# Column sums of values, GpSimd's addition, and eight buffers of squares in an attention and feed-forward kernel

**Profiler page.** One profiled execution on the slowest core, in us unless ns is written; L12 is line 12 of the kernel. 1 busy time (PEld: TensorE's weight loads), 2 busy tenths in 40 slices (PEclk: granted clock), 3 DMA queues, 4 the chain that ended last, 5 costly groups with the idle time before them and its releaser, 6 DMA issues.

```text
span 590.4 us, 15032 instructions; the slowest of 8 cores (582.5 to 590.4 us)
## 1 busy us (share of the span) xinstructions
PE 532.7 (90%) x5436; PEld 242.3 (41%) x5436; DVE 324.8 (55%) x731; ACT 351.3 (60%) x454; POOL 76.5 (13%) x124
## 2 busy tenths in 40 slices
PE   2989999998899999999899999999899999898533
PEld 0556644443344444343344434344343444344221
DVE  0113456632577667644767487534768645555565
ACT  0210065555556567576677678877869898997012
POOL 9512000422410122120100000000000000000000
PEclk9999999999899999999999999999999899999757
DMA  7999993349730459355302310220004003200201
GB/s 107 156 162 160 196 167 80 91 120 146 185 57 20 126 105 139 67 134 133 59 22 90 92 37 21 93 91 19 13 12 154 21 19 97 77 12 21 81 0 72
DMA packets 32136, 50.93 MB, mean 86 GB/s; under 512 B 11200, under 2 KB 13248, under 8 KB 32064
## 3 DMA queue, kind: packets, MB, share of 16 engines
q0 software_dynamic: 14976, 31.46, 30.2%
q1 hardware_dynamic: 17088, 18.51, 10.1%
HBM read 61.13 MB, written 8.52 MB: 118 GB/s over the span
## 4 chain that ended last, share of the span: by engine, by line
PE 60%; DMA 20%; DVE 6%; issue 5%; SPq 3%; ACT 3%; POOL 1%; DVEq 0%; ACTq 0%; POOLq 0%
PE fb L1051 27%; PE ps L1148 10%; PE ob L1179 8%; DMA zscr<-rz 7%; DMA zg<-rzb 6%; PE zb L1209 6%; DMA slot<-xT 4%; PE ps L1051 4%; DMA rzb<-zscr 3%; ACT u L1266 2%; PE ob L1051 1%; PE ob L1171 1%; SPq L919 1%; PE fb L1120 1%; PE zb L1051 1%
## 5 line engine op out<-in xcount | busy, mean ns | idle before, releaser
L1266 ACT ACTIVATE u<-ps 128x1024 f16<-128x1024 f32 (+2 forms) x288 | 268.6, 976 | 116.0 <-PE ps L1148 114.1
L1179 PE MATMUL ob<-u,vx 128*64 128x256 f16 (+3 forms) x864 | 105.4, 309 | 0.2 <-DVE u L1366 0.2
L1148 PE MATMUL ps<-qT,kT 64*128 64x256 f16 (+3 forms) x864 | 97.5, 304 | 3.6 <-ACT u L1266 3.2
L1051 PE MATMUL fb<-slot,wr 128*64 128x512 f16 x512 | 68.7, 381 | 1.4 <-DVE x L1405 1.4
L1051 PE MATMUL fb<-wo_sb,slot 128*64 128x512 f16 x448 | 64.2, 386 | 4.6 <-POOL slot L986 3.8
L1366 DVE SCALAR_TENSOR_TENSOR u<-u,cst_sb 128x256 f16<-128x256 f16 (+1 forms) x88 | 48.3, 555 | 31.1 <-ACT u L1266 30.4
L1051 PE MATMUL fb<-wf_sb,xqT 128*64 128x512 f16 x464 | 60.9, 381 | 1.8 <-DVE qT L1342 1.4
L1209 PE MATMUL zb<-u,cst_sb 128*1 128x256 f16 (+3 forms) x864 | 61.1, 300 | 1.5 <-DVE rzb L1375 1.5
L1179 PEld LDWEIGHTS ob<-u,vx 128*64 128x64 f16 x864 | 40.6, 109 | 44.6 <-issue 30.7
L1051 PE MATMUL fb<-wv_sb,slot 128*64 128x512 f16 x416 | 52.4, 380 | 0.0
L1279 ACT ACTIVATE junk<-x 128x1024 int8<-128x1024 f32 x32 | 33.8, 1058 | 30.9 <-DVE x L1405 20.7
(11 more groups left out here) (123 smaller groups left out, 547.7 us busy)
## 6 DMA issues: line engine op xcount, KB each, us to landing
x<-x_tok POOLq DMA_DIRECT2D x16, 512.0 KB, 4.5
out<-x SPq DMA_DIRECT2D x16, 512.0 KB, 3.5
rzb<-zscr SPq DMA_DIRECT2D x48, 128.0 KB, 2.9
slot<-xT POOLq DMA_DIRECT2D x16, 256.0 KB, 18.6
wr<-wk POOLq DMA_DIRECT2D x16, 256.0 KB, 8.7
wr<-wq POOLq DMA_DIRECT2D x16, 256.0 KB, 4.4
wk_sb<-wk POOLq DMA_DIRECT2D x8, 256.0 KB, 14.2
wv_sb<-wv POOLq DMA_DIRECT2D x8, 256.0 KB, 33.4
```

The lines of the kernel that those rows point to most:

```text
L1051: m = tensor.matmul(bk[r:r + 64, :], src[:, at + r: at + r + 64], moving, start=start, stop=stop, tile_position=(0, r))
L1148: m = tensor.matmul(pt[:, ab * 512 + col: ab * 512 + col + w], kT[r:r + 64, p * T + kt * 128: p * T + (kt + 1) * 128], qT[r:r + 64, at + q ...
L1179: m = tensor.matmul(ob[r:r + 64, qo:qo + w], vx[:, at:at + 64], u[:, ab * 512 + col: ab * 512 + col + w], start=False, stop=(i == n - 1 an ...
L1266: scalar.activation(dst, src, AF.Square, bias=RSQRT2, scale=RSQRT2).then_inc(s_square, 1)
```

**Old kernel.**

| | before |
|---|---|
| median of 3 runs (range) | 591.91 us (589.35 to 592.74) |
| profiled execution, its own time | 591.96 us |
| its span, slowest core (all cores) | 590.4 us (582.5 to 590.4) |
| busy: PE, DVE, ACT, POOL | 532.7, 324.8, 351.3, 76.5 us |
| PE busy from 60 to 540 us | 462.6 of 480 us |
| ACT busy from 450 to 540 us | 81.3 of 90 us |
| ACT idle before L1266, waiting for PE L1148 | 114.1 us |
| granted clock 548 to 560, 560 to 575, 575 to 590.4 us | 0.77, 0.54, 0.80 |

**Computes.**

```python
q = proj(Wq) * d ** (-0.5); k = proj(Wk); v = proj(Wv)      # 16 heads of 64
s = einsum('bhqd,bhkd->bhqk', q, k)
attn = where(causal, 1.0 + s + 0.5 * s * s, 0.0)            # = 0.5 + 0.5 * (1 + s)**2
z = sum(attn, axis=-1) + 1e-6
y = (einsum('bhqk,bhkd->bhqd', attn, v) / z) @ Wo.T
x = layernorm(x + y)
x_scale = maximum(max|x| per row, 1e-6) / 127;  x_q = round(x / x_scale) as int8
x = layernorm(x + (x_q @ weight_q.T) * x_scale * weight_scale + bias)
```

**Change tried.** The step matmuls are gone. The block sums are now made with the values as weights and a 128x8 matrix of zeros and ones as moving data, so that the sums lie on the partitions on which outputs lie; VectorE keeps a running sum, and GpSimd adds it to the spilled outputs of each group and pair. There are eight buffers `u`, and the sums over keys are made for up to four tiles in a row. The last pair's z is spread by one float32 matmul and inverted on 128 partitions, without DMA. Transposes are cut in two halves of columns, and the statistics of the last two token tiles have fewer steps.

```diff
-NU = 6
+NU = 8
 LOOK = 4
+Z_TILES = 4
...
-        if len(to_sum) > 1 or (to_sum and tiles[to_sum[0]][2] == tiles[to_sum[0]][3] - 1):
+        if len(to_sum) >= Z_TILES or any(tiles[h][2] == tiles[h][3] - 1 for h in to_sum):
             emit_zsums()
...
-        of = to_sum[:1 if i == n - 1 else 2]
+        of = to_sum[:min(Z_TILES, n - i)]
...
-            put("scalar", ready, 0.6 if wide else 0.4, 0, ("spill_a", kk))
+            put("scalar", ready, 0.6 if wide else 0.4, 0, ("spill_a", kk),
+                lambda t: put("gpsimd", max(t, at[("sums", GROUPS[g][0] // 512, kk % NP // 4)]),
+                              1.4 if wide else 0.8, 0, ("add", kk)))
...
+        def add(kk):
...
+            gpsimd.tensor_tensor(ov, ov, vsum[c][:, at:at + n, None].broadcast_to([128, n, 128]),
+                                 ALU.add).then_inc(s_add, 1)
...
         def norm(kk):
...
-            lane.wait_ge(s_spill_a, nth["spill_a", kk])
+            lane.wait_ge(s_add, nth["add", kk])
...
         def block_sums(n, j, c, part):
...
-                m = by_columns(bk, sel, 63 - j, vx[:, kt * VROW + lo: kt * VROW + hi], j == 0, j == end - 1)
-            else:
-                lane.wait_ge(s_sums, nth["sums", c - 1, part])
-                m = by_columns(bk, fold, 0, bs[(c - 1) % 2][:, lo:hi], False, True)
+            for k in range(4):
+                lane.wait_ge(s_values, nth["values", c, k, part])
+                m = by_columns(bk[:, j * 5: j * 5 + 5], vx, (4 * c + k) * VROW + p * VB,
+                               later[:, 3 - k: 8 - k], k == 0, k == 3)
...
             for j in range(NCH):
-                m = tensor.transpose(pt[:, j * 128:(j + 1) * 128], xq[t % 2][:, j * 128:(j + 1) * 128], ident)
+                for r in (0, 64):
+                    m = tensor.transpose(pt[r:r + 64, j * 128:(j + 1) * 128],
+                                         xq[t % 2][:, j * 128 + r: j * 128 + r + 64], ident, tile_position=(0, r))
...
+        def spread_sums(n):
...
+            tensor.matmul(fb[groups[n][1]][:, 0:256], spread_sel[:, :], rzb[o.buffer[NK - 1][0]][:, 0:256],
...
         def outputs(s):
...
-                for r in (0, 64):
-                    tensor.matmul(ob[r:r + 64, 0:nq], bs[c % 2][:, p * VB + r: p * VB + r + 64],
-                                  step[:, q0 % 512: q0 % 512 + nq], start=True, stop=False,
-                                  tile_position=(0, r))
...
         def sums(c, part):
...
-            vector.tensor_copy(dst[:, lo:hi], bk[:, 0:hi - lo]).then_inc(s_sum_hi, 1)
-            lane.wait_ge(s_sum_hi, nth["sums", c, part])
-            vector.tensor_tensor(dst[64:128, lo:hi], bk[64:128, 0:hi - lo], dst[64:128, lo:hi],
-                                 ALU.subtract).then_inc(s_sums, 1)
...
+            vector.scalar_tensor_tensor(dst, bk, 0.5, past.broadcast_to([128, 4, 5]),
+                                        ALU.mult, ALU.add).then_inc(s_sums, 1)
...
+        def last_norm():
+
+            bk = own("B")
+            b, nq = o.buffer[NK - 1][0], width(NK - 1)
+            link(vector.tensor_scalar(rzb[b][:, 0:nq], bk[:, 0:nq], EPS_Z, None, ALU.add))
+            linked()
+            link(vector.reciprocal(rzb[b][:, 0:nq], rzb[b][:, 0:nq]))
...
+            vector.tensor_tensor(place_of(NK - 1), osb[b][:, 0:nq], rzb[b][:, 0:nq], ALU.mult).then_inc(s_norm_v, 1)
...
+        def one_moments1(t):
...
+            link(vector.tensor_scalar(M1(*m), S1a(*m), S1b(*m), INV1024, ALU.add, ALU.mult))
+            linked()
+            link(vector.tensor_scalar(q, M1(*m), M1(*m), -1.0, ALU.mult, ALU.mult))
```

More of the change, by code:

```diff
@@ L37 @@
 UNIT_US = 0.219
+SUM_US = 0.35
 FORM_US = 0.11
@@ L209, in evac @@
         elif kind == "S":
-            put("vector", ready, 1.4, 1, ("sums",) + of, freed)
+            put("vector", ready, 0.25, 1, ("sums",) + of, freed)
         elif kind == "A":
@@ L215, in evac @@
             put("vector", ready, 1.3, 2, ("bias",) + of)
+        elif kind == "B":
+            put("vector", max(ready, at[("add", NK - 1)]), 1.5, 0, ("norm_v", NK - 1),
+                lambda t: (freed(t), at.update({("norm", NK - 1): t})))
         else:
@@ L253, in emit @@
         def emit(self):
-            form("turn" if self.name[0] == "T" else "halves of columns")
+            form("whole" if self.name[0] == "B" else "halves of columns")
             o.add(o.tensor, "fill", self.n, self.i)
-            pe["now"] += 0.5 if self.name[0] == "T" else UNIT_US
+            pe["now"] += {"T": 0.5, "B": 0.5, "S": SUM_US}.get(self.name[0], UNIT_US)
             self.i += 1
@@ L454, in output_ready @@
             return False
+        if i == n - 1 and not there(("sums", GROUPS[g][0] // 512, p // 4)):
+            return False
         if i == 0:
-            if not there(("sums", GROUPS[g][0] // 512, p // 4)):
-                return False
             kk = g * NP + p
@@ L487, in emit_zsums @@
         o.add(o.tensor, "zsums", *of)
-        pe["now"] += UNIT_US
+        pe["now"] += UNIT_US * len(of) / (1 if g == 0 else 2)
         for h in of:
@@ L526, in finish @@
         if which == "a":
-            put("scalar", ready, 0.6 if wide else 0.4, 0, ("spill_a", kk))
+            put("scalar", ready, 0.6 if wide else 0.4, 0, ("spill_a", kk),
+                lambda t: put("gpsimd", max(t, at[("sums", GROUPS[g][0] // 512, kk % NP // 4)]),
+                              1.4 if wide else 0.8, 0, ("add", kk)))
         else:
-            put("vector", ready, 0.72 if wide else 0.45, 0, ("spill_b", kk), gather)
+            put("vector", ready, 0.72 if wide else 0.45, 0, ("spill_b", kk), gather if kk < NK - 1 else None)
     o.buffer, o.zsum_of = {}, {}
@@ L640, in plan @@
             given["p"], given["r"] = 0, 0
+            if g == LAST:
+                put("sync", pe["now"], 1.0, 0, ("load_spread",))
         total = phase_units[g] + POST_UNITS[g]
@@ L679, in plan @@
     usable["n"] = 8
+    posts.insert(0, Job(("B",), 1, lambda: there(("spill_b", NK - 1))))
     while projections or posts or active:
@@ L718, in build_nc @@
     d_biasb = nc.dram_tensor("biasb", [128, D], F32, kind="ExternalInput").ap()
-    d_cst = nc.dram_tensor("cst", [128, 1222], F16, kind="ExternalInput").ap()
+    d_cst = nc.dram_tensor("cst", [128, 398], F16, kind="ExternalInput").ap()
+    d_spread = nc.dram_tensor("spread_sel_in", [128, 128], F32, kind="ExternalInput").ap()
+    d_row = nc.dram_tensor("spread_row_in", [128, 256], F16, kind="ExternalInput").ap()
     d_out = nc.dram_tensor("out", [T, D], F32, kind="ExternalOutput").ap()
@@ L739, in build_nc @@
     slot = [sb(f"slot{i}", NCH * 512, F16) for i in range(3)]
+    ring_at = place[0]
     wr = sb("wr", WRING * D, F16)
+    spread_sel = sb("spread_sel", 128, F32, at=ring_at)
+    spread_row = sb("spread_row", 256, F16, at=ring_at + 512)
     wv = sb("wv_sb", 2 * NCH * 512, F16)
@@ L754, in build_nc @@
     biasb = sb("biasb_sb", D, F32)
-    bs = [sb(f"bs{i}", VROW, F16) for i in range(2)]
-    cst = sb("cst_sb", 1222, F16)
+    vsum = [sb(f"vsum{c}", NP * 5, F32) for c in range(QC)]
+    cst = sb("cst_sb", 398, F16)
     consts = sb("consts", 8, F32)
@@ L762, in build_nc @@
     tri2, ident = cst[:, 0:256], cst[:, 256:384]
-    sel, fold, step = cst[:, 384:576], cst[:, 576:704], cst[:, 704:1216]
+    later = cst[:, 384:392]
     assert place[0] <= nc.sbuf_usable_end, place[0]
     c_eps = consts[:, 1:2]
-    ones = cst[:, 1221:1222]
+    ones = cst[:, 397:398]
     def st(i):
@@ L794, in build_nc @@
     s_keys_a, s_queries_a = sem("keys_a"), sem("queries_a")
-    s_const, s_keys_v, s_queries_v, s_values, s_sums, s_sum_hi, s_mask, s_spill_b = (
-        sem("const"), sem("keys_v"), sem("queries_v"), sem("values"), sem("sums"), sem("sum_hi"),
+    s_const, s_keys_v, s_queries_v, s_values, s_sums, s_mask, s_spill_b = (
+        sem("const"), sem("keys_v"), sem("queries_v"), sem("values"), sem("sums"),
         sem("mask"), sem("spill_b"))
@@ L812, in build_nc @@
     s_ring = sems("l_ring", WRING)
+    s_spread = sem("l_spread")
     s_xl, s_store = sems("l_xl", NX1), sems("store", NX1)
@@ L922, in sync_program @@
                                d_z[b, nq:2 * nq][None, :].broadcast_to([64, nq])).then_inc(s_zb[b], 16)
+            elif item[0] == "load_spread":
+                lane.wait_ge(s_filled, max(filled(*w) for w in o.ring_order))
+                sync.dma_start(spread_sel[:, :], d_spread).then_inc(s_spread, 16)
+                sync.dma_start(spread_row[:, :], d_row).then_inc(s_spread, 16)
             else:
@@ L930, in sync_program, with both @@
         sync.nop()
+    def both(kind, t):
+        return max(nth[kind, t, half] for half in range(2))
     def gpsimd_program(gpsimd):
@@ L979, in load @@
                                  d_xtok[t * 128:(t + 1) * 128, :]).then_inc(s_xl[t % NX1], 16)
+        def add(kk):
+            b, nq, p = o.buffer[kk][0], width(kk), kk % NP
+            q0 = GROUPS[kk // NP][0]
+            c, n = q0 // 512, nq // 128
```

(139 more changed lines are left out.)

24 lines of the change are left out of this document (9 added, 15 removed).

**Forecast.** TensorE was taken to set the end, busy 462.6 of 480 us. Gains of 7.0 + 8 - 4.4 + 4 = 14.6 us, less 2 us, gave 579 us, with 571 to 587 in 8 of 10 cases.

**Outcome.** The edit saved 2.5% of the run time.

The changed kernel took 576.7 us (median of 4 runs, 574.36 to 577.09) against 591.48 us before (median of 4): a ratio of 0.9745, with a 95% interval of 0.9706 to 0.9785, or 14.8 us between the medians. The profiled execution took 576.32 us, its slowest core 574.8 us.

The account below looks back on a forecast made before the run.

Parts of the forecast that it names:

- The removed step matmuls: On TensorE, 24 step pairs of 512 columns and 16 of 256 go, at a 0.22 us pitch: 7.0 us gained.
- Eighty visits fewer to the z sums: On TensorE, half of 160 visits go, each with one change of tile form of about 0.1 us: 8 us gained.
- The narrow block sums: On TensorE, 256 five-column matmuls at 0.05 us (12.8 us) replace 38 wide and fold pairs (8.4 us): 4.4 us lost.
- The tail: At the end, the last key sum stays on chip, its product due by 548 us; with shorter statistics, 4 us gained.
- Two microseconds taken off for ScalarE and GpSimd: ScalarE already busy 81.3 of 90 us late; 40 GpSimd additions delay spills and may slow VectorE: 2 us off the gain.
- The rival that narrow matmuls go at their load records' 110 ns: On TensorE, block sums cost 28.2 us instead of 8.4, eating all gains: about 595 us; chance of slower 0.06.

**Why the prediction was right, and which terms were wrong.**

Forecast were 579 us and a gain of 12.9 us; measured were 576.7 us and 14.8 us. The main cause is the one that was named: TensorE is busy nearly all the time, and 19.9 us of its work between 60 us and the last z sum were taken away (464.2 to 444.4 us, medians of the cores). But two terms of the sum were off by about 8 us each, in opposite ways, and that they cancelled is luck: the total is closer than its terms.

- **The removed step matmuls, forecast at 7.0 us by their pitch, the 0.22 us from start to start of a pair, and not by the durations in their records, 14 us in all: right.** With the same 40 pairs put back on zeros, the kernel took 7.7 us more (4.3 to 11.1 by the intervals) and TensorE was busy 6.6 us more. This is the one term that an experiment isolates in full, and about half of the gain.
- **Eighty visits fewer to the z sums (a visit is a run of these matmuls on TensorE), forecast at 8 us: the step that failed is "one change goes with each visit: 8 us" as a term of time.** As work it was even low: with visits of two tiles again, busy time rose by 11.0 us. But idle time fell by 7.0 and the tail by 2.5 us, and the kernel was only 2.7 us slower, give or take 4; with two tiles and six buffers, as before, it took 575.9 us, no more than the change. So eight buffers and visits of four brought no time that these runs can tell from nothing. In the traces, TensorE's waits of scores for ScalarE's squares go from 3.9 to 7.0 us (medians of the cores), and the product of the next-to-last pair slips behind the last pair's reciprocal. Which of the further waits comes from the length of the visits, and which from the planner's different order, stays open. The Trainium skill, "TensorEngine Tiling (Array Packing)", Key Properties, says that a change of tiling mode drains TensorE; the traces fit that: 0.54 us for a visit of eight matmuls against 0.64 us for two visits of four, 0.1 us a visit.
- **The narrow block sums, forecast as a loss of 4.4 us at 50 ns for each of the 256 matmuls, an estimate that no row beside it measured: their pace was mis-sized, and by pace the loss is a gain.** They run at 19 ns (64 in 1.24 us), 5.0 us in all, against 8.4 us for the wide pairs before: 3.4 us less. What the term brought in time no run shows, because one of TensorE's longest waits lies just before some of them, 2.5 to 5.7 us (below). Made three times, they added 13.7 us: 8 to 10 us by their pace, and some 6 us by an estimate from the lower clock level, at which TensorE was busy for 23.1 us instead of 11.1. The Trainium skill, "TensorE: Matmul & The Clock Gate", LDWEIGHTS, puts a weight load at its columns divided by 1.2 in ns, so 53 ns for 64 columns, which, with one load after the other, would make an estimate of 13.6 us; the trace, at 19 ns for load and matmul together, decides against it here.
- **The tail, forecast at 4 us: right in size, 4.2 us, but not by the way that was named.** With the last z through memory again the tail was only 1.3 us longer. The last product did come early, 5.2 us after the copy instead of 10.9, but it comes in VectorE's order ahead of the product of the pair before, which waited for nothing else, with a 1.75 us reciprocal in front of both. TensorE was idle for 2.84 us on all eight cores, and on five of them it then ran at half clock for some 3 us. That leaves about 3 us for the shorter statistics and the order; no run here parts them, and with visits of two tiles the tail was another 2.5 us shorter.
- **Two microseconds taken off for ScalarE and GpSimd: too few for what came back, and mostly not for that reason.** Idle time grew by 9.6 us. By what TensorE waited for (medians of the cores), the waits for ScalarE's squares went from 3.2 to 7.0 us; these came with the visits of four, as with visits of two they were 3.9. The waits for VectorE to copy queries out of a bank went from 0.8 to 5.2 us. Most of this is one wait near 105 us: VectorE stands at an instruction that waits 2.6 to 4.4 us for z from memory, and the copy that would free the bank for the block sums is behind it. The kernel before had that DMA wait on VectorE too (1.3 to 3.7 us), but TensorE's waits there came to only 0.5 to 3.4 us; with visits of two tiles it waits there too, 5.4 us with eight buffers and 2.7 with six. With GpSimd's additions cut to one column the idle time was still 20.0 us against 23.4, and the time stayed at 577.9 us, so they are a small part of it at most.
- **The clock, which the sum left out.** TensorE's busy time at the lower clock level went from 3.4 to 11.1 us before the last z sum. An estimate from this, at half speed, is some 4 us of the removed work; the first such stretch begins within or just behind the wait near 105 us on all eight cores.
- **The rival that narrow matmuls go at their load records' 110 ns, with 595 us:** excluded by the 19 ns.

A second reading comes from the kernel with visits of two tiles and six buffers, which has the other parts of the change only. It took 0.969 of the time before (0.9635 to 0.9745), 15.1 to 21.6 us less. In its profiled execution, the fastest of four, TensorE was busy 10.0 us less, as much as the 6.6 us of the step pairs and the 3.4 us of the block sums together, and the tail was 7.2 us shorter. The step pairs, the block sums and the tail are thus enough for the whole gain. That visits of four and two more buffers took some of it away again is not shown: the intervals of the two kernels overlap.

**What to carry to other kernels.**

Count the work taken from a busy engine by the distance from start to start, and then ask in which order the freed time is used: of 19.9 us less work on the bounding engine, 9.6 came back as idle time. Longer stretches of one kind of work save changes of form but make the other engines wait for their turn, so they should be timed alone and not only as part of a larger change. An early result on an in-order engine can still hold up an older one that is next to it in the queue. And when the bounding engine gets faster, look for the instruction of another engine that frees its next bank, and for what that instruction stands behind: here it was a wait for a DMA, which the longer work had covered.

**What the runs showed of the hardware.**

- Matmuls of five columns with a weight load of 64 columns each, in alternating column halves, start every 16 to 19 ns; records of 172 ns for the matmul and 112 to 119 ns for its load say nothing of it.
- In a run of 192 narrow matmuls, TensorE stood still for 3.3 to 5.1 us after 160 of them, waiting for nothing that the profile shows, while the core's DMA engines were fully busy (a share of 1.07). After 104 of them at another place it stood still for 1.0 to 1.6 us, at a share of 0.95. A run of 64 at a share of 1.06 showed none. All sixteen gaps, two on each core, ended 1.2 to 1.6 us after a packet of 16 KB had landed in the DMA queue that the profile calls "instruction". That points to TensorE waiting for its instructions, but no run tested it.
- The same wait did not bring the same clock. All eight cores of the changed kernel had TensorE idle for 2.84 us in the tail; behind it five fell to the lower level, where 36 matmuls took 5.4 to 5.7 us, and three stayed at full clock, where they took 4.1 us. Stretch of core 6, one of the five:

```profile
537.20:540.00 2.80, 2.73 (x14) 1.47 (x16) 1.82 (x6) 0.29 (x1) 0.00 (x0) 0.50 0.00 0
```

With two tiles and six buffers TensorE was idle for 1.4 to 1.6 us there, and all eight cores stayed at full clock. Core 2:

```profile
534.30:538.00 3.70, 3.64 (x34) 2.42 (x36) 3.19 (x10) 0.30 (x1) 0.00 (x0) 1.00 0.04 17
```

The first runs at 1.2 GHz and the second at 2.4 GHz, so 14 matmuls start in 2.8 us there and 34 in 3.7 us here.
- A float32 reciprocal of 128x256 on VectorE took 1.75 us, where a copy of the same shape, or a product of it written as float16, takes 0.42 us.
- GpSimd's float32 addition of 128x512 with a broadcast operand took 1.04 us, its product written as float16 1.27 us.
